# Joining the last two row groups of 256 rows into one of 512 in a two-layer graph attention kernel

**Profile.** How to read it: one execution, slowest core, us unless ns; L and a number is a source line. 1 busy time by engine, 2 the same in 40 slices (tenths; PEclk the granted TensorE clock), 3 DMA queues, 4 the chain that set the end, 5 groups by cost and what they waited for, 6 DMA issues and landing times. The chain is left out here.

```text
span 849.0 us, 22039 instructions; the slowest of 8 cores (843.1 to 849.0 us)
## 1 busy us (share of the span) xinstructions
PE 646.2 (76%) x9606; PEld 628.3 (74%) x9606; DVE 682.2 (80%) x931; ACT 720.9 (85%) x850; POOL 99.4 (12%) x158
## 2 busy tenths in 40 slices
PE   1579887785998589885977769775698868696993
PEld 0468887784988589885877769765697858586993
DVE  2589878967898788967798699967689777979867
ACT  0499999779787979879999999859889899789772
POOL 4331000100101010110001000010010100020100
PEclk9999999998999989998999969989799989999997
DMA  9999999999999999999999999999999999999900
GB/s 143 85 85 85 86 87 87 86 87 82 83 86 87 87 86 87 88 85 83 86 88 87 88 86 88 86 85 87 84 85 87 86 88 86 87 86 88 82 6 16
DMA packets 19253, 71.04 MB, mean 84 GB/s; under 512 B 2128, under 2 KB 2512, under 8 KB 19024
## 3 DMA queue, kind: packets, MB, share of 16 engines
q0 software_dynamic: 18432, 67.12, 94.5%
q1 hardware_dynamic: 576, 2.36, 1.1%
q10 hardware_dynamic: 144, 0.10, 0.1%
HBM read 270.63 MB, written 0.26 MB: 319 GB/s over the span
## 5 line engine op out<-in xcount | busy, mean ns | idle before, releaser
L854 PE MATMUL acc<-G,a 128*128 128x130 f16 x7904 | 533.9, 228 | 100.7 <-DVE a L1140 96.9
L854 PEld LDWEIGHTS acc<-G,a 128*128 128x128 fp8e4 x7904 | 511.7, 102 | 110.6 <-DVE a L1140 99.2
L593 ACT ACTIVATE a<-srow,bigd 128x1024 uint8<-128x1024 f32 x448 | 475.6, 1143 | 30.1 <-PE acc L854 30.1
L1132 DVE TENSOR_TENSOR a<-ring,a 128x1024 uint32<-128x1024 uint32 x98 | 119.7, 1222 | 90.2 <-ACT a L593 81.2
L461 POOL DMA_DIRECT2D ring<-adj x105 | 56.2, 535 | 603.7 <-DVE a L1140 596.0
L1122 DVE TENSOR_TENSOR entries<-entries,ring 128x1024 uint32<-128x1024 uint32 x99 | 120.7, 1219 | 0.0
L1140 DVE TENSOR_TENSOR a<-ring,a 128x1024 uint32<-128x1024 uint32 x98 | 119.4, 1219 | 0.0
L876 PE MATMUL S<-late 128*128 128x130 f16 x384 | 51.6, 224 | 24.3 <-issue 24.3
L628 ACT ACTIVATE late<-srow,bigd 128x1024 uint8<-128x1024 f32 x56 | 59.7, 1143 | 0.0
L876 PEld LDWEIGHTS S<-late 128*128 128x128 fp8e4 x384 | 38.4, 100 | 25.4 <-issue 25.4
L876 PE MATMUL S<-late,kept 128*128 128x130 f16 x384 | 51.9, 225 | 0.0
(11 more groups left out here) (177 smaller groups left out, 623.7 us busy)
## 6 DMA issues: line engine op xcount, KB each, us to landing
ring<-adj POOLq DMA_DIRECT2D x105, 512.0 KB, 22.4
kept<-adj POOLq DMA_DIRECT2D x18, 512.0 KB, 53.8
late<-adj POOLq DMA_DIRECT2D x5, 512.0 KB, 92.6
xs<-x SPq DMA_DIRECT2D x1, 1792.0 KB, 15.3
xs<-x SPq DMA_DIRECT2D x1, 256.0 KB, 3.6
out<-ex SPq DMA_DIRECT2D x2, 128.0 KB, 2.8
wp<-weights ACTq DMA_DIRECT2D x1, 98.0 KB, 3.7
```

The lines of the kernel that those rows point to most:

```text
L593: r = nc.scalar.activation(to[:, b], srow_of(0, g)[:, 0:rows], ACT.Relu, bias=bigd[0][:, blocks * l + b:blocks * l + b + 1], scale=BIG)
L854: r = nc.tensor.matmul(chunk(g, k), tile[:, n, b * P:(b + 1) * P].bitcast(FP8), G0[:, near_blocks * l + n, c].rearrange("p t e -> p (t e)" ...
L1132: tts(u32(to), u32(tile), u32(to), ALU.bitwise_and).then_inc(a1_ready, 1)
```

**Timings so far.**

| | before |
|---|---|
| median of 3 runs | 856.21 us (854.2 to 856.81) |
| the profiled execution | 850.76 us, its slowest core's span 849.0 us (eight cores: 843.1 to 849.0) |
| granted TensorE clock, mean of each core | 0.914 to 0.933 |
| busy: TensorE, VectorE, ScalarE | 646.2, 682.2, 720.9 us |
| DMA, share of the span of the queue that loads the adjacency | 94.5% |
| DMA share by stretch, 780:790, 790:800, 800:810, 810:820 us | 1.02, 0.99, 0.62, 0.02 |
| TensorE busy in the same stretches | 6.45, 10.00, 9.87, 8.65 us |
| VectorE busy in the same stretches | 8.96, 7.40, 8.96, 7.70 us |

**Task.**

```
h = relu(layernorm(x)); x = x + gat0(h, adj)      # x: 8192 x 64, adj: 8192 x 8192, 0/1
h = relu(layernorm(x)); x = x + gat1(h, adj)

def gat(h, adj, W, a):
    Wh = h @ W
    e = leaky_relu((Wh @ a1)[:, None] + (Wh @ a2)[None, :], 0.2)
    attention = softmax(where(adj > 0, e, -9000), axis=1)
    return elu(attention @ Wh)
```

**Change tried.** The groups of 256 rows (blocks 60, 61 and blocks 62, 63) become one of 512 (blocks 60 to 63), with eight jobs in place of four and four. The number of jobs stays at 128, as does the size of each load; the host lays the last pieces out accordingly. The chain that stood at the positions `EIGHTH`, during the last four jobs and just behind them, is gone. In the tail the chain and layer 1's part of the last group have four blocks instead of two, of which ScalarE compares two and VectorE two (before: one each). `UNITS_LATE`, the units of the seventh group's products that run between jobs, has four entries in place of five, each one or more jobs later, and the order of the products in the tail is new. The chain of the group of 512 before it, at `CLOSE`, stays as it was.

```diff
-GROUPS = tuple((b, 8) for b in range(0, 56, 8)) + ((56, 4), (60, 2), (62, 2))
+GROUPS = tuple((b, 8) for b in range(0, 56, 8)) + ((56, 4), (60, 4))
...
-EIGHTH = (4, 5, 5, 5, 6, 6, 8, 8, 9, 9, 10, 10, 12, 12, 15, 16, 16)
-STAGES = (USUAL,) * 6 + (SIXTH, CLOSE, EIGHTH)
-PARTS = tuple((b // 8, b, 4) for b in range(0, 56, 4)) + ((7, 56, 4), (8, 60, 2), (9, 62, 2))
+STAGES = (USUAL,) * 6 + (SIXTH, CLOSE)
+PARTS = tuple((b // 8, b, 4) for b in range(0, 56, 4)) + ((7, 56, 4), (8, 60, 4))
-UNITS_LATE = {121: 2, 122: 3, 123: 0, 124: 1, 126: 4}
+UNITS_LATE = {122: 2, 123: 3, 124: 0, 125: 1}
...
         def place_of(g, k):
-            free = 3 * banks_of[SMALL]
-            if g <= SMALL:
-                return k
-            return free + k if g == SMALL + 1 else free + 6 + k if k < 3 else free + 4
+            return k if g <= SMALL else 3 * banks_of[SMALL] + k
...
 # ScalarE, tail
             q = NG - 1
-            second_compare(len(PARTS) - 2, range(2))
             group_exps(q)
             square(MB + q)
             rectify(MB + q)
             copy_wh(MB + q)
             factors(MB + q)
-            second_compare(len(PARTS) - 1, (0,))
+            second_compare(len(PARTS) - 1, (0, 1))
...
 # TensorE, tail
             q = NG - 1
-            left = [u for u in range(6) if u not in UNITS_LATE.values()]
-            last_products(ENDS, left)
-            earlier_sums(left)
-            last_products(q - 2, range(6))
-
-            last_products(ENDS, (6, 7))
+            last_products(q - 1, range(HB))
+
+            last_products(ENDS, range(HB, NB))
             turn(MB + q)
             multiply(MB + q)
-            earlier_sums((6, 7))
-            last_products(q - 2, (6, 7))
-            last_products(q - 1)
+            earlier_sums(range(HB, NB))
+            last_products(q - 1, range(HB, NB))
             sum_nodes(1)
             last_products(q)
...
 # VectorE, tail
             variance(MB + q)
-            second_masks(len(PARTS) - 2)
             sum_nodes(1)
             columns(MB + q)
-            second_compare(len(PARTS) - 1, (1,))
+            second_compare(len(PARTS) - 1, (2, 3))
             factors(MB + q)
             low_part(MB + q)
             second_masks(len(PARTS) - 1)
```

More of the change, by code:

```diff
@@ L343, in compared @@
             if is_pair(s):
[L344 to L347, removed]
+                return by_block(kept[:, PAIR_PLACES[l // 2] + l % 2], g)
             return by_block(a1[:, (in_turn(s) - 1) % RING], g)
@@ L458, in load @@
                 else:
-                    piece = adj[FULL][j + jobs_of[g] * (g == NG - 1)][int(g > FULL)]
+                    piece = adj[FULL][j][g - FULL]
                     source = piece.rearrange("p (b i) -> p b i", i=GROUPS[g][1] * P)
@@ L849, in products @@
                                 before = min(g - 1, SMALL - 1)
[L850 to L853, removed]
+                                pe.wait_ge(sums_read, first_bank[before] + bank_of(g, k) + 1)
                             r = nc.tensor.matmul(chunk(g, k), tile[:, n, b * P:(b + 1) * P].bitcast(FP8),
@@ L1127, in above @@
                 if is_ahead(s):
-                    dve.wait_ge(c_ahead, 1 if s == AHEAD_JOB else 2 * group_of(s)[1] + 3)
+                    dve.wait_ge(c_ahead, 1 if s == AHEAD_JOB else group_of(s)[1] + 2)
                 else:
@@ L1495, in parts @@
             i, b = divmod(t, PB)
-            if i == CORES - 1 and b < 4:
-                return [(slice(j * PB, (j + 1) * PB), adj[i][j][0].rearrange("p (n i) -> p n i", i=4 * P), b * P)
+            if i == CORES - 1:
+                return [(slice(j * PB, (j + 1) * PB), adj[i][j][b // 4].rearrange("p (n i) -> p n i", i=4 * P), b % 4 * P)
                         for j in range(CORES)]
[L1499 to L1502, removed]
             return [(slice(j * PB + half * LB, j * PB + (half + 1) * LB), adj[i][j][half], b * P)
@@ L1717 @@
                 m[_PIECE.format(i, j)] = pieces[(i + core) % CORES][(j + core) % CORES]
-        last = [b.T.reshape(NB, P, own).transpose(1, 0, 2) for b in (blocks[core - 1][(j + core) % CORES] for j in range(CORES))]
         for j in range(CORES):
-            l, rows = j % 4, slice(512 + j // 4 * 256, 768 + j // 4 * 256)
-            halves = last[j][:, :, 0:512], np.concatenate([last[2 * l][:, :, rows], last[2 * l + 1][:, :, rows]], axis=1)
-            m[_PIECE.format(CORES - 1, j)] = np.stack([h.reshape(P, -1) for h in halves])
+            last = blocks[core - 1][(j + core) % CORES].T.reshape(NB, P, own).transpose(1, 0, 2)
+            m[_PIECE.format(CORES - 1, j)] = np.stack([last[:, :, h * 512:(h + 1) * 512].reshape(P, -1) for h in range(2)])
         in_maps.append(m)
```

**Effect.** New time over old: 1.004, so close to no change.

| | before | after |
|---|---|---|
| median of 9 runs each | 856.21 us (854.06 to 857.72) | 861.09 us (857.66 to 861.81) |
| ratio to before | | 1.004, 95% interval 1.0023 to 1.0058 |
| the profiled execution | 850.76 us, slowest core's span 849.0 us | 857.66 us, slowest core's span 855.8 us |
| granted TensorE clock, mean of each core | 0.914 to 0.933 | 0.913 to 0.927 |
| busy: TensorE, VectorE, ScalarE | 646.2, 682.2, 720.9 us | 649.7, 680.9, 719.3 us |

What follows compares the result with a forecast made beforehand. The prediction took TensorE, nearly saturated from 788 us, to bound the kernel until the last product, then the last group's chain on VectorE. Terms -3.6 + 4.0 + 0.5 = +0.9 us gave 857.1 us, range 853.5 to 861.0.

Steps and rivals of the forecast that it cites:

- likeliest case: Whole kernel: time within 0.3% of before, given a chance of 0.58.
- a way there: Strongest way to the other side: last product only 1 us earlier, low clock costs 2 us in output sums; 861.2 us.
- The last load has landed by 806 us, so the loads don't hold the end: Last jobs: all loads are in by 806 us, so no engine waits for them at the end.
- the last product 3.6 us earlier: End of the jobs: removing the eighth chain brings TensorE's last product before the tail from 821.8 to near 818.2 us.
- The four-block chain: Tail, after the last product: the last group's chain on four blocks adds about 4.0 us.
- Up to the centring: First stretch of the tail's chain, through input sum and centring: four blocks add some 0.8 us.
- Behind the centring: Rest of the tail's chain: W's copies 0.5 us, comparison 0.8, factors 0.8, AND and XOR 1.1.
- TensorE's clock behind the chain: Last 64 products: after 4 to 5 us idle, at 0.108 us each, they cost perhaps 0.5 us more.
- The 32 added last products hide behind VectorE's checks: Output part: the 32 added last products on TensorE run behind VectorE's checks, adding no time of their own.

**Why the prediction was wrong in its likeliest case.**

The prediction was 857.1 us, within 0.3% of before, with a range of 853.5 to 861.0. The kernel took 861.09 us beside 856.21, a ratio of 1.004 (1.0023 to 1.0058); the median lies just above the range, and the likeliest case, "within 0.3%", is probably not what happened (slower by over 0.3% had been given 0.30). The prediction had named a way there: a last product only 1 us earlier and 2 us lost to the low clock, 5 us in all. The first half of it came about; the clock cost less than half of what this way gave it.

**The main cause.** The kernel got slower because the tail's chain, in which VectorE has no other work to do meanwhile, now handles four blocks in each step instead of two. From the last sums to the last layer 1 masks it takes 15.48 us instead of 11.41, +4.07 us (mean of eight cores), and the output part behind it 11.50 instead of 10.64, +0.86 us. With the last group's chain and its layer 1 part (masks and products) cut back to two blocks, and the eight jobs and all else kept, the changed kernel took 0.9962 of before (0.9946 to 0.9978), with 10.75 and 10.64 us in these two parts. The removed chain gave back 0.72 us only (0.7 to 1.6 us in three executions with the same jobs).

**The step that failed: "The last load has landed by 806 us, so the loads don't hold the end", and with it "the last product 3.6 us earlier".** Measured: the last sums 0.72 us earlier (up to 1.6). The 806 us were read from the DMA share, a mean of 16 engines that falls to 0.48 in 804:808 in the kernel before. The last load of that core had been issued at 790.8 us and took 21.0 us to land: 811.8 us, with VectorE's last AND at 812.99. So the last jobs had about 1.2 us of room, and the 7 us that the removed chain freed on VectorE turned into two waits for loads, 2.60 and 3.02 us on the slowest core. Without the loads of the last two jobs the changed kernel reached its last sums 3.04 us ahead of the kernel before without them, not far from the 3.6 us that had been counted, and took 1.0016 of before (0.9998 to 1.0033). So this term was nearly right for a kernel that doesn't wait for its last loads, and this one does.

**What follows a late load mattered as well.** Between the last job's AND and its XOR stood the layer 1 masks of the group before, 2.45 us. Put ahead of the AND, into the wait, they brought the last sums 2.57 us earlier in the trace (45.72 against 48.29 us), with the last loads in place as early as without them (45.69). So by the trace the wait cost time only because these masks stood behind it; another order of VectorE's work was enough to take it out of the path. The timings of that kernel, 1.0037 of before (1.0018 to 1.0056), don't show this gain, so it is not shown for the whole kernel's time.

**The four-block chain: 4.0 us forecast, 4.07 measured, in part by luck.** Up to the centring 0.8 us was forecast and 0.91 measured (5.60 instead of 4.69 us). But with the chain cut back to two blocks this stretch took 4.03 us, so two more blocks cost about 1.6 us in it, twice the forecast. It came out near 0.8 because something was given back that the prediction did not count: in the kernel before, ScalarE had comparisons of the eighth group (2.17 us) ahead of the exponentials of the tail's chain and reached these 0.8 us after their values were ready; after the change it has none there. As a whole, four blocks in place of two cost 4.73 us, and 0.66 came back. Behind the centring 3.2 us was forecast and 3.2 measured. There the way it was done holds: take the duration of the same line at the other size from the group of 512 before it. Two operations on 260 elements take 0.84 us together and one on 520 takes 0.70, so joining two groups saves a little of each pair, but the elements of both halves now stand in the tail. By the Trainium skill ("VectorE: DVE Perf Modes", section "The TRN2 errata — SBUF-src ops pay a fixed extra latency per instruction") an fp32 addition of two tensors of N elements takes (N + 151) / 0.96 ns; the estimate from it for 260 and 520 elements is 0.43 and 0.70 us. By that formula, the trace agrees: 0.42 to 0.43 and 0.69 to 0.70 us.

**TensorE's clock behind the chain: 0.5 us forecast, 0.86 measured.** The forecast had 4 to 5 us of idle time there. TensorE idled 3.55 us before the last products instead of 0.89, was granted 0.50 (1.2 GHz), and ran one product in 0.108 us instead of 0.059; VectorE and ScalarE waited for banks of sums. 52 products put into the idle time kept the granted clock at 1.00 and brought the output part from 11.50 to 10.77 us. What is left over before's 10.64, 0.13 us, is a reduction in front of the output that takes 0.41 us for 256 elements instead of 0.28 for 128.

**"The 32 added last products hide behind VectorE's checks": right at full clock only**, as the same run shows: with the clock at 1.00 VectorE's first half of the output stood in one piece, with no wait for them.

Sum of the terms: -3.6 + 4.0 + 0.5 = +0.9 us forecast; -0.72 + 4.07 + 0.86 = +4.2 us by the traces (3.4 to 4.2 with the other two values of the first term); 2.0 to 5.0 us by the timings.

**What to carry to other kernels.**

When the landing of a load is what counts, read it from its issue and its time to landing, not from the fall of the mean DMA share: here the share had fallen to 0.08 in 808:812 while the last load landed at 811.8 us. Before counting a gain from work removed ahead of an engine, work out when its other inputs are there; with 1.2 us of room a gain counted at 3.6 us became 0.7 to 1.6. When an engine waits for a load, look for work behind it in the order that could run in the wait. A term that comes out right can still be two errors: here 4.07 was 4.73 less 0.66. And in a last stage like this one, where one dependent chain runs alone, the smaller piece was better: two pieces of 256 rows cost more operations in total, but half of them ran beside other work.

**What the runs showed of the hardware.**

- The last two loads on the slowest core were issued 0.6 us apart (793.0 and 793.6 us) and took 16.6 and 21.5 us to land, while the mean DMA share was 0.40 in 808:812 and 0.12 in 812:814. In the kernel before it was 16.8 and 21.0 us. Whether an earlier issue would have made them land earlier was not tried.
- A gap ahead of a job's 64 products cost more on some cores than on others: after the change the reductions ended 6.0 us after the last XOR on three cores and 4.4 us on five. On one of the three, the granted clock was 0.97 in 818:820, 0.50 in 820:822 and 0.68 in 822:824 after an idle time of 2.27 us; on the slowest core, of the five, the idle time was 1.55 us and the clock stayed at 1.00. The length of the idle time alone does not decide it: the three cores had idled 2.07, 2.27 and 2.51 us, and another of the five had idled 2.30 us and stayed at 1.00. What does was not tested.
- The position of job 120 in the span differed by up to 7 us among the cores of one execution (770.12 to 777.15 us after the change, 767.9 to 774.29 before). The time of the kernel is that of its slowest core, so effects of 1 to 2 us in the tail are seen in the traces, counted from a common point, and hardly in the timings.
